# Delta loop of a decoder kernel: another order of small works around the chunk products, and the key squares on ScalarE

**Profile.** One profiled execution on the slowest core, in us unless ns is written; L12 is line 12 of the kernel. 1 busy time (PEld: TensorE's weight loads), 2 busy tenths in 40 slices (PEclk: granted clock), 3 DMA queues, 4 the chain that ended last, 5 costly groups with the idle time before them and its releaser, 6 DMA issues. The chain is left out here.

```text
span 2438.3 us, 76614 instructions
## 1 busy us (share of the span) xinstructions
PE 1920.1 (79%) x33175; PEld 1344.5 (55%) x33175; DVE 1512.1 (62%) x3258; ACT 1007.0 (41%) x2026; POOL 753.5 (31%) x825
## 2 busy tenths in 40 slices
PE   6989898989859680578888889898887768855774
PEld 4656565656647440156656556666565556643553
DVE  4656565666563458486868687776958242576444
ACT  3535344444413271246554546454554413312222
POOL 0111111111107450344544435353515100203773
PEclk9989898989859885689999999999998865556886
DMA  4000000000021210100000000000000020010114
GB/s 178 11 1 11 10 11 2 6 2 2 2 85 49 68 48 9 43 3 12 8 11 8 11 8 12 8 16 3 8 3 8 2 105 3 2 35 26 52 53 130
DMA packets 42511, 64.95 MB, mean 27 GB/s; under 512 B 5988, under 2 KB 27244, under 8 KB 41412
## 3 DMA queue, kind: packets, MB, share of 16 engines
q1 hardware_dynamic: 35140, 45.62, 5.7%
q0 software_dynamic: 7040, 14.43, 2.1%
HBM read 41.22 MB, written 18.81 MB: 25 GB/s over the span
## 5 line engine op out<-in xcount | busy, mean ns | idle before, releaser
L2760 POOL TENSOR_TENSOR delta_scaled_beta_k<-delta_scaled_beta_k,delta_decays 128x256 f32<-128x256 f32 x160 | 144.8, 927 | 197.1 <-PE bank L2329 197.1
L2889 DVE COPY_PREDICATED delta_neg_a_and_p_t<-delta_level_int,bank 128x512 f32<-128x512 uint8 x192 | 163.8, 922 | 34.3 <-PE bank L2329 29.1
L308 PE MATMUL bank<-attn_w_value_out,attn_z_self_t 128*64 128x512 f32 x512 | 144.8, 681 | 40.4 <-DVE attn_cross_attended_t L720 36.3
L697 POOL TENSOR_TENSOR attn_probs<-attn_probs,attn_row_sum 128x512 f32<-128x512 f32 x64 | 65.5, 1044 | 358.3 <-DVE attn_row_sum L779 358.3
L2329 PE MATMUL bank<-weights_sb,delta_scaled_beta_k 64*64 64x64 f32 x6144 | 120.4, 226 | 39.7 <-POOL delta_scaled_beta_k L2760 15.2
L599 ACT ACTIVATE attn_probs_t<-bank 128x512 f32<-128x512 f32 x128 | 71.2, 595 | 193.0 <-PE bank L407 193.0
L2557 ACT ACTIVATE delta_two_less_ax<-bank 128x512 f32<-128x512 f32 x160 | 86.1, 597 | 148.5 <-PE bank L2350 147.0
L2926 DVE STREAM_TRANSPOSE delta_inverse_t<-delta_inverse 64x512 f32<-64x512 f32 (+1 forms) x192 | 135.3, 705 | 13.1 <-ACT delta_inverse L2563 11.4
L2329 PEld LDWEIGHTS bank<-weights_sb,delta_scaled_beta_k 64*64 64x64 f32 x6144 | 107.3, 140 | 64.2 <-issue 61.6
L299 PE MATMUL bank<-attn_z_self_t,weights_sb 128*128 128x256 f32 x512 | 126.4, 386 | 6.7 <-ACT attn_cross_keys L579 3.0
L764 DVE TENSOR_REDUCE attn_row_max<-bank 128x8 f32<-128x512 f32 x128 | 82.4, 686 | 52.9 <-PE bank L377 28.3
(11 more groups left out here) (540 smaller groups left out, 4783.7 us busy)
## 6 DMA issues: line engine op xcount, KB each, us to landing
weights_sb<-in_w_moe_dram SPq DMA_DIRECT2D x1, 4352.0 KB, 16.3
z_rows<-moe_z_all SPq DMA_DIRECT2D x16, 256.0 KB, 2.3
weights_sb<-moe_outs SPq DMA_DIRECT2D x8, 512.0 KB, 7.2
weights_sb<-in_w_delta_dram SPq DMA_DIRECT2D x1, 2816.0 KB, 9.1
weights_sb<-in_ctx_tok_dram SPq DMA_DIRECT2D x8, 264.0 KB, 6.1
attn_x_channels<-in_x_dram SPq DMA_DIRECT2D x8, 256.0 KB, 3.1
weights_sb<-in_w_self_dram SPq DMA_DIRECT2D x2, 1024.0 KB, 8.7
attn_ctx_channels<-in_ctxT_dram SPq DMA_DIRECT2D x8, 256.0 KB, 2.6
```

Source lines behind the costliest of these rows:

```text
L308: last = pe.matmul(out_[64 * hh:64 * hh + 64, :], zA[:, g % 2, 64 * b:64 * b + 64], vo[:, hh, 512 * half:512 * half + 512], start=True, st ...
L2760: pool.tensor_tensor(r_[:, :, 0, :], r_[:, :, 0, :], a_[:, :, 1, 0:1].to_broadcast([128, T // (2 * c), c]), ALU.mult)\
L2889: last = dve.copy_predicated(second(AP[:, eo, hps(P), :, :, :].rearrange("p h b i n -> p (h b i) n"), c), m_, two[eo][:, :].rearrange("p ( ...
```

**Old kernel.**

| what | value |
|---|---|
| median of 3 runs | 2436.44 us (2427.93 to 2438.04) |
| the profiled execution's own time | 2440.06 us |
| its span | 2438.3 us |
| TensorE, VectorE, ScalarE, GpSimd busy, share of the span | 79%, 62%, 41%, 31% |
| delta loop, about | 1010 to 1975 us of the span |
| one turn of it, six of them with front, core and tail | 107 us |
| busy in the turn from 1451 to 1558 us: PE, DVE, ACT, POOL | 94.47, 84.34, 58.38, 50.93 us |
| PE clock granted there | 0.97 |

**Task.**

```python
h = silu(causal_conv(rms(x)))
q, k, v = heads(h @ Wq), heads(h @ Wk), heads(h @ Wv)
q = q / (norm(q) + 1e-06)
k = k / (norm(k) + 1e-06)
...
def step(carry, ins):
    ...                                    # spike, alpha, beta from the membrane
    s = s * alpha[..., None]
    pred = einsum('bhk,bhkv->bhv', kt, s)
    s = s + (beta * kt)[..., None] * (vt - pred)[:, :, None, :]
    out = einsum('bhk,bhkv->bhv', qt, s)
    return ((s, mem), out)
...
y = y * rsqrt(mean(y * y) + EPS) * head_norm_w
y = x + y @ Wo * gate
z = rms(y, ff_norm_w)
y = y + silu(z @ Wff1) * (z @ Wff3) @ Wff2
```

**Change tried.** ScalarE now writes the squares of the keys from their PSUM bank before it copies the keys out; GpSimd keeps the squares of the queries alone. The key projections 2 and 3 go between the two pairs of sums of squares, and ScalarE reads them before it forms the first inverse. The second product of level 1 and the sums of squares 2 and 3 change places around them. Late in the turn the key norms (`f_bk`), the feed-forward pairs (`t_ff`) and the last inverse steps are laid in another order on all engines, the second pair of scaled keys (`f_kr`) goes behind the outputs `o`, and GpSimd unpacks the spikes before it resets the matrix. In the middle VectorE takes the decays 2 and 3 (`f_al`) ahead of the output's norm (`t_y`).

```diff
@@ FILLS (order in which the two shared banks are filled) @@
                 has("k", it + 1, 0, 1)
-                has("ss", it - 1, 0, 1, 2, 3)
+                has("ss", it - 1, 0, 1)
                 has("k", it + 1, 2, 3)
+                has("ss", it - 1, 2, 3)
                 has("q", it + 1, 0, 1)
@@ TensorE: f_nrm @@
-                            pe.wait_ge(s["squared"], 8 * g + 4 * q + j + 1)
+                            pe.wait_ge(s["q_squared" if q else "k_squared"], 4 * g + j + 1)
@@ TensorE, per turn @@
                         if core:
                             products(it, 0, 1)
+                        if front:
+                            f_kq("k", it + 1, 2, 3)
+                        if core:
+                            products(it, 1, 0)
                         if tail:
                             t_ss(it - 1, 2, 3)
-                        if core:
-                            products(it, 1, 0)
-                        if front:
-                            f_kq("k", it + 1, 2, 3)
                         if core:
                             products(it, 1, 1)
...
                             t_ff(it - 1, 1)
+                        if core:
+                            xw(it, 4, 1)
+                            products(it, 5, 1)
                         if front:
                             f_bk(it + 1, 0, 1)
                         if core:
-                            xw(it, 4, 1)
-                            products(it, 5, 1)
+                            ax(it, 5, 0)
                         if tail:
                             t_ff(it - 1, 2)
+                        if core:
+                            ax(it, 5, 1)
                         if front:
                             f_bk(it + 1, 2, 3)
                         if core:
-                            ax(it, 5, 0)
-                            ax(it, 5, 1)
+                            values(it, 0)
                         if tail:
                             t_ff(it - 1, 3)
+                        if core:
+                            xw(it, 5, 0)
                         if ahead:
                             f_au(it + 2)
                         if core:
-                            values(it, 0)
-                            xw(it, 5, 0)
+                            values(it, 1)
                         if tail:
                             t_dn(it - 1)
                         if core:
-                            values(it, 1)
                             xw(it, 5, 1)
                         if front:
                             f_kr(it + 1, 0, 1)
                         if core:
                             y(it, 0)
                             y(it, 1)
+                            o(it, 0)
+                            o(it, 1)
                         if front:
                             f_kr(it + 1, 2, 3)
-                        if core:
-                            o(it, 0)
-                            o(it, 1)
@@ ScalarE: f_kq @@
                         for j in js:
                             act.wait_ge(s[kind + "_ps"], nth_of(kind, g, j))
-                            act.activation(kq[:, g % 2, 0 if kind == "k" else 1, j, :], J[at_fill[kind, g, j] % 2][:, :], ACT.Copy)\
-                                .then_inc(s[kind + "_rd"], 1)
+                            out_ = J[at_fill[kind, g, j] % 2]
+                            if kind == "k":
+                                if g >= 3 and j == 0:
+                                    act.wait_ge(s["dn_ps"], g - 2)
+                                if g >= 1:
+                                    act.wait_ge(s["nrm_part"], 8 * g)
+                                if g >= 1 and j == 3:
+                                    act.wait_ge(s["q_sum"], g)
+                                act.activation(sqk[:, j, :], out_[:, :], ACT.Square).then_inc(s["k_squared"], 1)
+                            act.activation(kq[:, g % 2, 0 if kind == "k" else 1, j, :], out_[:, :], ACT.Copy).then_inc(s[kind + "_rd"], 1)
@@ ScalarE, per turn @@
                             rstd(it - 1, 1)
                             square(it - 1, 3)
+                        if front:
+                            f_kq("k", it + 1, 2, 3)
                         if core:
                             first_inverse(it, 0)
...
                             first_inverse(it, 1)
                         if front:
-                            f_kq("k", it + 1, 2, 3)
                             f_kq("q", it + 1, 0, 1)
...
+                            x_out(it, 2, 0)
+                            x_out(it, 2, 1)
                         if tail:
                             t_rstd(it - 1)
                         if core:
-                            x_out(it, 2, 0)
-                            x_out(it, 2, 1)
...
                             x_out(it, 4, 1)
+                            w_out(it, 5, 0, 1)
                         if tail:
                             t_silu(it - 1, 2)
                         if core:
-                            w_out(it, 5)
+                            w_out(it, 5, 2, 3)
+                            values(it, 0)
                         if tail:
                             t_silu(it - 1, 3)
+                        if core:
+                            x_out(it, 5, 0)
...
@@ GpSimd @@
-                    def squares(kind, g):
+                    def squares(g):
                         for j in range(HDP):
-                            n = (0 if kind == "k" else 4) + j
...
-                            if 8 * g + n >= 4:
-                                pool.wait_ge(s["nrm_part"], 8 * g + n - 3)
...
-                            pool.tensor_tensor(sqk[:, n % 4, :], x_, x_, ALU.mult).then_inc(s["squared"], 1)
+                            pool.wait_ge(s["q_rd"], nth_of("q", g, j))
+                            pool.wait_ge(s["nrm_part"], 8 * g + j + 1)
+                            x_ = kq[:, g % 2, 1, j, :]
+                            pool.tensor_tensor(sqk[:, j, :], x_, x_, ALU.mult).then_inc(s["q_squared"], 1)
...
-                        if front:
-                            squares("k", it + 1)
...
-                            squares("q", it + 1)
+                            squares(it + 1)
...
+                        if 1 <= it + 2 < NG:
+                            spikes(it + 2)
                         if front:
                             reset(it + 1)
                         if core:
                             z_tok(it)
-                        if 1 <= it + 2 < NG:
-                            spikes(it + 2)
@@ VectorE, per turn @@
-                        if tail:
-                            t_y(it - 1)
                         if core:
                             masked(it, 4, 0)
                             scale(it, 3, 0)
                             scale(it, 3, 1)
-                            turned(it, 2, 0)
                         if front:
                             f_al(it + 1, 2)
                             f_al(it + 1, 3)
                         if tail:
-                            t_z(it - 1)
+                            t_y(it - 1)
                         if core:
                             masked(it, 4, 1)
                             scale(it, 3, 2)
                             scale(it, 3, 3)
+                            turned(it, 2, 0)
+                        if tail:
+                            t_z(it - 1)
+                        if core:
                             turned(it, 2, 1)
...
                             masked(it, 6, 0)
+                            turned(it, 4, 0)
                         if tail:
                             t_hidden(it - 1, 1)
+                        if core:
+                            masked(it, 6, 1)
                         if front:
                             f_bk(it + 1, 0, 1)
                         if core:
-                            turned(it, 4, 0)
-                            masked(it, 6, 1)
+                            turned(it, 4, 1)
                         if tail:
                             t_hidden(it - 1, 2)
                         if front:
                             f_bk(it + 1, 2, 3)
-                        if core:
-                            turned(it, 4, 1)
                         if tail:
                             t_hidden(it - 1, 3)
```

More of the change, by code:

```diff
@@ L2726, in _ @@
                         if core:
-                            values(it, 0)
-                            x_out(it, 5, 0)
+                            values(it, 1)
                         if front:
@@ L2775, in spikes @@
                         pool.tensor_copy(SPK[g % 2].rearrange("p j (b t) -> p (j b) t", t=S), spk8[:, :, :].rearrange("p t n -> p n t")).then_inc(s["spikes"], 1)
-                    def squares(kind, g):
+                    def squares(g):
                         for j in range(HDP):
-                            n = (0 if kind == "k" else 4) + j
```

(15 more changed lines are left out.)

**Effect.** New time over old: 1.0083, so slower.

The changed kernel takes 2454.53 us (median of 10 runs, 2447.51 to 2463.42), the kernel before 2436.19 us (10 runs, 2427.49 to 2439.04): a ratio of 1.0083, 95% interval 1.0064 to 1.0102. It is 18.3 us slower. The profiled spans are 2457.5 and 2438.3 us. The delta loop holds all of it: its first instructions stand at 995.9 us before and 994.2 us after, and the next stage's first load at 1973.5 us and 1991.9 us.

The account below looks back on a forecast made before the run. VectorE was taken to pace a turn's first half, and a chain of TensorE, two shared banks and their readers the second. Gain 2.4 less cost 1.3 is 1.1 us a turn, some 8 us over seven turns: 2428 us, 2402 to 2449.

Parts of the forecast that it names:

- The cost of the key part: First half of a turn: ScalarE's added squares and earlier key copies delay the first inverse, costing 1.3 us a turn.
- the step after it: First half: VectorE's masks start 1.7 and some 2 us later; idle time takes up about 1 us, leaving 1.3 us.
- The third wait: Second half: TensorE's 2.42 us before the sums for the norms, waiting for decays; its removal counted as nothing, VectorE being full.
- The late gain: Second half: TensorE's waits of 0.87 and 1.50 us before the key norms go, as ready inverse steps stand there; 2.4 us a turn.
- Moving the last scaled keys: End of the turn: the last scaled keys go behind the outputs; counted as nothing.
- The strongest way to the slower side: Both masks delayed in full, VectorE passes on 2.4 us a turn, bank waits only move: 2453 us; slower by over 0.5%: 0.19.

**Why the prediction was wrong.**

It said 2428 us with 2402 to 2449, and a gain as the likeliest case; 2454.5 us came, 18.3 us slower.

The main cause of the measured outcome, the largest single cost in it, is the key part: the squares on ScalarE together with keys 2 and 3 ahead of the first inverse. With it put back whole the kernel took 1.0013 of the kernel before (0.9995 to 1.0031), where the changed kernel takes 1.0083: 17 us. With the decays and the output's norm in their old order it took 1.0050 (so the middle cost 8 us), with the spikes unpacked where they were 1.0034 (12 us), and the kernel before with the late part alone took 0.9943 (a gain of 14 us). Each of these sizes is known to about 6 us, so the key part is not the largest beyond doubt. With their signs the four shares sum to 0.94% for a measured 0.83%, so they add up within the noise. One step that the change left in its place matters as much: with the residual addition moved behind its neighbour on GpSimd, the kernel took 1.0009 of the kernel before.

- **The cost of the key part was sized at 1.3 us a turn, 9 us in all.** It was 17 us. The first inverse did move back, by 2.05 us in its first half where the forecast had 3.8, and masks waited for it, but in the turn that was read the first mask kept its place and the second came 1.3 us later, less than the 1.7 and 2 us forecast. (The working is loose too: some 2 us less about 1 us is about 1 us, not 1.3.) What failed was the step after it: VectorE was taken for the only one that sets the pace there. TensorE had two costs of its own. ScalarE's list holds the first query's copy behind the first inverse, and TensorE stood 2.84 us for it ahead of the counts (16 matmuls over the spikes, on the way to the output projection). That wait alone cost nothing, but in five of the six full turns the counts behind it ran slower, mostly 3.6 us in place of 1.95, at a granted clock of 0.67. With the squares taken back and the order kept, the counts started as early as with both taken back (24.43 and 24.50 us into the turn) and took 1.13 us longer, for 0.31%. With the order taken back and the squares kept they started 1.30 us later, since the squares stand in ScalarE's list ahead of what TensorE needs next, for 0.32%. The sum also took all turns alike, where turn 0 lost 4.0 us.
- **The third wait, for the decays, was counted as nothing, as VectorE was said to be full there.** The middle cost 8 us (0.33%) where it could have gained. The prediction looked at VectorE alone and did not follow the norm's step, which the change puts off, to its reader on GpSimd. The residual waits for it, at the head of GpSimd's list, and it grew from 10.17 to 14.69 us of standing, with the scaling behind it. With the residual moved behind the scaling and nothing else changed, the kernel took 1.0009 of the kernel before, 18 us less than the changed one; the stretch from the decays to the sums for the norms took 11.62 us a turn, where it took 14.95 us in the kernel before. The trace of before had the row for it: a 10 us wait of GpSimd on exactly the step that the change puts off.
- **Unpacking the spikes earlier was not in the sum at all.** It cost 12 us (0.49%). The cast takes 4 us and fell on scalings of VectorE, in the turn that was read on two that took 5.03 us in place of 1.27. With it put back alone they took 1.28 us. The Trainium skill has the rule ("GPSIMD Engine Reference", "1. Specifications"): GpSimd shares its SBUF interfaces with VectorE, in contention with instructions that have two SBUF inputs, among others. The trace agrees: the scalings, with two such inputs, stretched fourfold, while transposes of one input beside GpSimd's squares kept their 0.71 us.
- **The late gain was 2.4 us a turn, some 17 us.** Alone it measured 14 us (ratio 0.9943). This step held: the waits ahead of the key norms, 2.1 us a turn before, are gone there. In the changed kernel the gain showed only as 1.8 us a turn from the feed-forward to the core's last products, since the cast fell into that stretch. Not foreseen was that the new late order also takes VectorE's beta step off the cast: 0.42 us, where it had been 3.65 to 3.79 in five turns.
- **Moving the last scaled keys was counted as nothing.** With the late part alone it loses about 0.4 us a turn, small.
- The strongest way to the slower side had 2453 us, by both masks 2.4 us later, a size that no row gives, and by waits for the banks that only move. The time was near, and mostly by luck: the masks came 0.2 and 1.4 us later in the mean of the six turns, the late part's waits did go, and GpSimd's queue, the cast and the slow counts were not in it.

Open: what the residual's move alone would give the kernel before, and how much of the late gain is the beta step. The key part's two costs are read from starts and lengths in the traces; no run changes the granted clock alone. Nearest to that are two turns of the changed kernel with the residual moved. Their counts start after the same wait, 24.72 and 24.81 us into the turn. In the first, at a granted clock of 0.50, they take 3.21 us and the output projection starts at 29.88 us; in the second, at 1.00, they take 1.95 us and it starts at 28.33 us.

**What to carry to other kernels.**

When a step is put off, look at all its readers, and in each reader's list at what stands behind it: an engine that is 30% busy can hold the fullest ones if the reader stands at the head of its in-order list. Work moved off an engine with room onto a chain that others wait for can be a loss, however short it is there: four squares of 0.6 us a turn cost 0.32% here. And moving a long GpSimd pass over SBUF into an idle gap of GpSimd is not free: here the time hung on what VectorE ran in that gap.

**What was not expected of the hardware.**

A GpSimd cast of 4 us stretched two VectorE scalings from 1.27 to 5.03 us, and itself grew from 3.92 to 4.46 us. The first of the two took its usual 0.68 us, and the second 4.44 us: it ended 0.55 us behind the cast, so VectorE all but stood until the cast had ended. And a wait of 2.84 us of TensorE, which did not itself make anything late, was followed by 16 matmuls of up to 689 ns, where they had taken 379 to 430, while in one of the six turns the same wait (2.86 us) was followed by matmuls at full speed (1.95 us for 16). The traces do not show what tells that turn from the others.
